# Two-layer graph attention: the scores of the next pair directly behind attend

## What was changed

TensorE issues the scores of the pair after this one directly behind attend of the pair before this one, ahead of the projection and of the last three matmuls of values; the scores of the first pair stand ahead of the loop. Attend writes the upper halves of the first two product banks of `acc` in every stage, and waits until the products' lower halves in these banks have been read. The seven products come in the order A11, S3, S2, A12, S1, S4, A22. VectorE and ScalarE follow: VectorE does the shift of the next pair's scores at the end of a slot and the residual at the start of the one after, ScalarE the exponentials ahead of the second save of the products. Some splits of x and of weights move too.

```diff
-        turned_banks(k):   acc[:, 0:2, :] if drained(k) else att[:, 2:4, :]
-        attended_banks(k): acc[:, 0:2, 0:2 * P] if drained(k) else att[:, 0:2, 0:2 * P]
+        turned_banks, attended_banks = att[:, 2:4, :], acc[:, 0:2, HALF:2 * HALF]
...
             def attend(pair):
                 pe.wait_ge(v_saved, pair + 1)
                 pe.wait_ge(probsT_saved, pair + 1).then_inc(attend_begun, 1)
+                rounds = min(pair + 2 + PAIRS, ALL_PAIRS)
+                if plain((rounds - 1) // PAIRS):
+                    pe.wait_ge(plain_saved, 2 * plain_rounds(rounds))
+                else:
+                    pe.wait_ge(chain_saved, 4 * chained(rounds))
+                    pe.wait_ge(diff_done, 2 * chained(rounds))
...
+            def attend_and_score(pair):
+                if pair > 0:
+                    attend(pair - 1)
+                if pair + 1 < ALL_PAIRS:
+                    scores((pair + 1) // PAIRS, (pair + 1) % PAIRS)
...
             def slot(k, p):                                  # TensorE
-                scores(k, p)
                 if r is None:
-                    transpose_probs(pair - 1, k)
-                    attend(pair - 1, k)
-                    for half in range(2 if within else 0):
-                        values(group + within[0], half)
+                    transpose_probs(pair - 1)
...
                 elif within:
-                    for e in (A11, A12, S2, S3, S1):
+                    for e in (A11, S3, S2, A12):
                         product(r, e)
-                    if pair > 0:
-                        transpose_probs(pair - 1, k)
-                    values(group + within[0], 0)
-                    product(r, S4)
-                    if pair > 0:
-                        attend(pair - 1, k)
-                    values(group + within[0], 1)
-                    product(r, A22)
+                    transpose_probs(pair - 1)
+                    product(r, S1)
...
+                if within:
+                    values(group + within[0], 0)
+                    if r is not None and not plain(k + 1):
+                        product(r, S4)
+                        product(r, A22)
+                    values(group + within[0], 1, (0,))
+                attend_and_score(pair)
+                if within:
+                    values(group + within[0], 1, (1,))
+                if pair > 0:
+                    project(pair - 1)
...
             def slot(k, p):                                  # VectorE
-                shift_scores(pair)
+                if pair >= 2:
+                    residual(pair - 2)
+                sum_probs(pair)
...
                 if seven:
                     add_side(r)
+                normalise_probs(pair)
+                if seven:
+                    add_diff(r, 1)
                 if pair >= 2:
                     normalise(pair - 2)
-                if seven:
-                    add_diff(r, 1)
...
+                if transposed(k, p):
+                    transpose_x(k + 2, transposed(k, p))
                 if seven:
                     add_diff(r, 0)
...
+                if pair > 0:
+                    split_y(pair - 1)
+                if (k, p) in LATE:
+                    split_pair(*LATE[k, p])
+                if pair + 1 < ALL_PAIRS:
+                    shift_scores(pair + 1)
...
-                if pair > 0:
-                    residual(pair - 1)
```

More of the change, by code:

```diff
@@ L67, in x_order @@
         return B11, B12, B21, B22
+    if group == 1:
+        return B11, B12, B21, B22
     if plain(group):
@@ L72, in x_order @@
         return T2, T3, T1, T4, B11, B21, B12, B22
-    return B11, B21, T2, T3, T1, B22, T4, B12
+    return B11, B21, T2, T3, T1, T4, B22, B12
 X_COUNT = {}
@@ L114 @@
         (STAGES + 1, 0): (1, 2, SUMMED), (STAGES + 1, 1): (1, 3, SUMMED)}
-SUMS_FIRST = {(0, 1): (0, 2), (0, 3): (0, 3), (STAGES + 1, 0): (1, 3)}
-SUMS_LAST = {(STAGES, 1): (1, 0), (STAGES, 2): (1, 1), (STAGES, 3): (1, 2)}
+SUMS = {(0, 1): (0, 2), (0, 2): (0, 3), (STAGES, 1): (1, 0), (STAGES, 2): (1, 1), (STAGES, 3): (1, 2), (STAGES + 1, 0): (1, 3)}
 MIX_SLOT = (2, 1)
@@ L583, in plain_product, with values @@
                     last.then_inc(plain_half, 1)
-            def values(v, half):
+            def values(v, half, kks=(0, 1)):
                 group, t = v // PAIRS, v % PAIRS
@@ L598, in values @@
                     pe.wait_ge(v_saved, v)
-                if half == 0 and v == PAIRS * (MIX_SLOT[0] + 1) + MIX_SLOT[1] + 1:
+                if v == PAIRS * (MIX_SLOT[0] + 1) + MIX_SLOT[1] + 1:
                     pe.wait_ge(bias_out_done, 2)
                 bank = first_v_bank(v) if v < PAIRS else acc[:, 2, :]
-                for kk in range(2):
+                for kk in kks:
                     for i, (xs, w) in enumerate(((x_hi, wvp_hi), (x_lo, wvp_hi), (x_hi, wvp_lo))):
@@ L608, in values @@
                                                 stop=(half == 1 and kk == 1 and i == 2))
-                if half == 1:
+                if half == 1 and kks[-1] == 1:
                     last.then_inc(v_ready, 1)
@@ L616, in scores @@
                     pe.wait_ge(v_saved, PAIRS)
-                if (k, p) == (0, 1):
-                    pe.wait_ge(masked_done, 1)
+                if PAIRS * k + p > 0:
+                    pe.wait_ge(masked_done, PAIRS * k + p)
                 if p == 0:
@@ L640, in scores, with transpose_probs @@
                 last.then_inc(scores_ready, 1)
-            def transpose_probs(pair, k):
+            def transpose_probs(pair):
                 pe.wait_ge(probs_done, pair + 1)
-                if not drained(k):
-                    pe.wait_ge(masked_done, pair + 2)
-                banks = turned_banks(k)
+                pe.wait_ge(masked_done, min(pair + 2, ALL_PAIRS))
+                banks = turned_banks
                 for t in range(8):
@@ L652, in transpose_probs, with attend @@
                 last.then_inc(probsT_ready, 1)
-            def attend(pair, k):
+            def attend(pair):
                 pe.wait_ge(v_saved, pair + 1)
                 pe.wait_ge(probsT_saved, pair + 1).then_inc(attend_begun, 1)
-                banks = attended_banks(k)
+                rounds = min(pair + 2 + PAIRS, ALL_PAIRS)
[4 more added lines that the diff above has]
+                    pe.wait_ge(diff_done, 2 * chained(rounds))
+                banks = attended_banks
                 for c in range(2):
@@ L722, in slot @@
                     plain_product(r, 0, 1)
-                    if not within:
-                        transpose_probs(pair - 1, k)
+                    if pair > 0:
+                        transpose_probs(pair - 1)
                     plain_product(r, 1, 0)
-                    if within:
-                        if pair > 0:
-                            transpose_probs(pair - 1, k)
-                        values(group + within[0], 0)
-                    if pair > 0:
-                        attend(pair - 1, k)
                     plain_product(r, 1, 1)
-                    if within:
-                        values(group + within[0], 1)
                 elif within:
-                    for e in (A11, A12, S2, S3, S1):
+                    for e in (A11, S3, S2, A12):
                         product(r, e)
-                    if pair > 0:
-                        transpose_probs(pair - 1, k)
-                    values(group + within[0], 0)
-                    product(r, S4)
-                    if pair > 0:
-                        attend(pair - 1, k)
-                    values(group + within[0], 1)
-                    product(r, A22)
+                    transpose_probs(pair - 1)
+                    product(r, S1)
                 else:
-                    for e in (A11, A12, S2, S3):
+                    for e in (A11, S3, S2, A12, S1):
                         product(r, e)
-                    transpose_probs(pair - 1, k)
-                    product(r, S1)
-                    attend(pair - 1, k)
+                    transpose_probs(pair - 1)
                     product(r, S4)
                     product(r, A22)
+                if within:
[9 more added lines that the diff above has]
+                    project(pair - 1)
                 if (k, p) == MIX_SLOT:
@@ L757, in slot @@
                     mix_bias(1, acc[:, 2, :])
-                if pair > 0:
-                    project(pair - 1)
                 for t in behind:
@@ L762, in slot @@
                         values(group + t, half)
+            scores(0, 0)
             for k in range(2 * STAGES):
@@ L766, in _ @@
                     slot(k, p)
-            transpose_probs(ALL_PAIRS - 1, LAST + 1)
-            attend(ALL_PAIRS - 1, LAST + 1)
+            transpose_probs(ALL_PAIRS - 1)
+            attend(ALL_PAIRS - 1)
             project(ALL_PAIRS - 1)
@@ L891, in save_values, with save_probsT @@
                 last.then_inc(v_saved, 1)
-            def save_probsT(pair, k):
```

(79 more changed lines are left out.)

## What the kernel has to compute

```python
qkv = x @ Wqkv + bqkv                       # split by heads into q, k, v
scores = einsum('bhnd,bhmd->bhnm', q, k) * scale
scores = where(adj + eye > 0, scores, finfo.min)
attn = softmax(scores)
y = einsum('bhnm,bhmd->bhnd', attn, v)
x = layernorm(x + y @ Wproj + bproj)        # once for each layer
```

## Where the time went without the edit

| what | value |
|---|---|
| time, median of 3 | 1832.03 us |
| profiled execution, time | 1831.23 us |
| profiled execution, span | 1829.4 us |
| granted TensorE clock, share of full speed | 0.995 |
| TensorE matmul busy | 1781.3 us (97%) |
| VectorE busy | 1456.7 us (80%) |
| ScalarE busy | 899.8 us (49%) |
| GpSimd busy | 814.7 us (45%) |
| chain that ended last, TensorE's share | 93% |
| spacing of matmul starts in a steady run, 512 / 256 columns | 0.23 / 0.12 us |

### One profiled run, no edit

How to read it: one execution, slowest core, us unless ns; L and a number is a source line. 1 busy time by engine, 2 the same in 40 slices (tenths; PEclk the granted TensorE clock), 3 DMA queues, 4 the chain that set the end, 5 groups by cost and what they waited for, 6 DMA issues and landing times.

```text
span 1829.4 us, 58304 instructions
## 1 busy us (share of the span) xinstructions
PE 1781.3 (97%) x25572; PEld 1527.5 (84%) x25572; DVE 1456.7 (80%) x1965; ACT 899.8 (49%) x1689; POOL 814.7 (45%) x776
## 2 busy tenths in 40 slices
PE   7999999999999999999999999999999999999996
PEld 6678888888888888888777888888888888888885
DVE  4779887888887888887867878888878888878887
ACT  5444554555554555554444445544545544545532
POOL 2445543445543445532225545553445553435511
PEclk9999999999999999999999999999999999999999
DMA  9132212222112222122422322212222212222111
GB/s 219 37 82 59 72 52 65 59 71 60 48 54 66 59 67 64 44 58 60 121 72 65 76 60 64 60 40 62 71 60 59 65 37 65 68 63 59 48 42 42
DMA packets 124524, 118.63 MB, mean 65 GB/s; under 512 B 8816, under 2 KB 88688, under 8 KB 124272
## 3 DMA queue, kind: packets, MB, share of 16 engines
q1 hardware_dynamic: 123632, 113.85, 24.9%
q10 hardware_dynamic: 640, 1.05, 0.3%
HBM read 81.31 MB, written 33.55 MB: 63 GB/s over the span
## 4 chain that ended last, share of the span: by engine, by line
PE 93%; DVE 2%; ACT 2%; POOL 1%; issue 1%; DMA 0%; SPq 0%; POOLq 0%; ACTq 0%; DVEq 0%
PE acc L548 33%; PE acc L605 20%; PE acc L688 19%; PE att L650 6%; PE att L637 5%; PE att L667 5%; PE acc L577 4%; PE att L605 1%; DVE wqk_lo L1028 1%; ACT v_rows L890 1%; POOL x_in L1265 0%; ACT probsT L895 0%; ACT x_hi L851 0%; DMA x_in<-in_x 0%; DVE x_res L1099 0%
## 5 line engine op out<-in xcount | busy, mean ns | idle before, releaser
L548 PE MATMUL acc<-x_hi,wqk_hi 128*128 128x256 f32 x1568 | 474.2, 302 | 6.6 <-DVE x_res L1099 6.6
L876 ACT ACTIVATE partial<-acc,bias_qkv 128x256 f32<-128x256 f32 x336 | 159.8, 476 | 584.8 <-PE acc L548 584.8
L548 PE MATMUL acc<-x_lo,wqk_hi 128*128 128x256 f32 x1568 | 443.9, 283 | 0.0
L548 PE MATMUL acc<-x_hi,wqk_lo 128*128 128x256 f32 x1568 | 441.6, 282 | 0.0
L1236 POOL TENSOR_TENSOR var_eps<-mean_var,epsilon 128x1 f32<-128x1 f32 x128 | 24.7, 193 | 934.1 <-DVE mean_var L1105 934.1
L548 PEld LDWEIGHTS acc<-x_hi,wqk_hi 128*128 128x128 f32 x1568 | 296.1, 189 | 40.9 <-DVE wqk_lo L1028 6.7
L548 PEld LDWEIGHTS acc<-x_lo,wqk_hi 128*128 128x128 f32 x1568 | 296.4, 189 | 9.4
L548 PEld LDWEIGHTS acc<-x_hi,wqk_lo 128*128 128x128 f32 x1568 | 297.0, 189 | 0.0
L1099 DVE TENSOR_TENSOR x_res<-acc,x_res 128x512 f32<-128x512 f32 x128 | 88.3, 690 | 186.0 <-PE acc L688 185.7
L1079 DVE TENSOR_REDUCE row_sum<-probs 128x16 f32<-128x1024 f32 x128 | 155.2, 1213 | 82.4 <-ACT probs L901 82.1
L890 ACT ACTIVATE v_rows<-acc 64x256 f32<-64x256 f32 x496 | 187.9, 379 | 65.9 <-PE acc L605 61.5
(11 more groups left out here) (97 smaller groups left out, 3332.8 us busy)
## 6 DMA issues: line engine op xcount, KB each, us to landing
x_res<-in_x SPq DMA_DIRECT2D x64, 256.0 KB, 2.8
hidden<-x_res SPq DMA_DIRECT2D x64, 256.0 KB, 2.2
x_in<-hidden SPq DMA_DIRECT2D x64, 256.0 KB, 4.6
x_res<-hidden SPq DMA_DIRECT2D x64, 256.0 KB, 2.7
out<-x_res SPq DMA_DIRECT2D x64, 256.0 KB, 2.2
x_in<-in_x SPq DMA_DIRECT2D x60, 256.0 KB, 5.5
w_raw<-in_L_gnn_Wqkv SPq DMA_DIRECT2D x96, 64.0 KB, 2.0
w_raw<-in_L_gnn_Wqkv SPq DMA_DIRECT2D x16, 128.0 KB, 6.0
```

What stands on the lines that cost most here:

```text
L548: last = nc.tensor.matmul(bank, w[:, e, kk, P * j:P * (j + 1)], xs[:, e, kk, :], start=(e in (A11, A12, S3) and kk == 0 and i == 0), stop= ...
L876: nc.scalar.activation(partial[:, step, :], chain_bank, ACT.Identity, bias=bias).then_inc(chain_saved, 1)
```

## Timing with the edit

Slower: a run takes 3.7% more time than it did.

The changed kernel takes 1900.41 us (median of 4, 1894.41 to 1904.08) against 1832.3 us: a ratio of 1.037, interval 1.0342 to 1.0399. It is 68 us slower. The profiled execution took 1901.98 us, its span is 1900.2 us, its mean granted clock 0.973 (0.995 before).

The account below looks back on a forecast made before the run. TensorE, busy 97% of the span, was taken to bound the kernel. 1832 - 17 (shape changes) - 5 (last stage) + 7 (new ties) + about 5 (VectorE late) = 1822 us, range 1802 to 1845.

Parts of the forecast that it names:

- the number of matmuls stays: In TensorE's list: the count of matmuls is unchanged and only a change of matmul shape goes; no size of its own.
- One entry into small matmuls and one exit less: TensorE, scores directly behind attend: 0.1 to 0.2 us saved in each of about 125 slots, 12 to 25 us.
- The new ties: Projection waits for VectorE's split of y, attend for the last add from the products' banks: 0.1 us each, 7 us together.
- slots in which VectorE is late: Allowance for slots where VectorE is late: about 5 us added to the time.
- VectorE's closed loop: Attend's add behind VectorE's work, split behind attend: 14.2 against 13.7 us in half the slots, near 1845 us; held less likely.
- The last stage: Values between transposes and attend cover a 1.2 us wait three times; with earlier scores at the end, 5 us saved.

## Afterwards

### Why the prediction was wrong

The prediction said 1822 us, faster, from durations of matmuls; the kernel took 1900.4 us, 68 us more than before.

- *The main cause, which the prediction did not have:* TensorE ran out of instructions. Its instruction stream comes in blocks of 256 (16 KB); attend and scores, 64 tiny matmuls and 64 weight loads each, are 256 instructions and now run back to back in 1.63 us (0.79 and 0.84). At the end of a block TensorE stood still 24 times, mostly for about 2 us, until the next block had come. Before half of these pauses the block had been run through in under 3 us; before the other half it had lasted longer, but the transfer of the next one had begun late, so that too little work was left to cover it. Behind 15 of the pauses its clock ran at the lower level, mostly for some 3 us. The 24 slots with such a pause are 62.3 us longer than before. With scores of half as many instructions the cost of the change fell from 68 to 12 us (1868.3 against 1856.4 us of the kernel before with the same scores); with three matmuls, 0.7 us, put between attend and scores the pauses halved, from 41.4 to 20.3 us.
- *The step that failed* is "the number of matmuls stays", from which it followed that TensorE's own work could only shrink. The time of each instruction was summed, and their delivery stood at nothing in the sum: 128 matmuls now run in 1.63 us, where before 64 in 0.84 us were always followed by longer ones.
- *One entry into small matmuls and one exit less, 0.1 to 0.2 us a slot:* right in kind, too small. A quiet slot went from 13.72 to 13.41 us, by 0.31.
- *The new ties, 7 us for both, and 5 us for slots in which VectorE is late:* mis-sized. The projection's wait for the low part of y grew from 8.9 to 18.0 us, nearly all in the first and last stages of a layer; attend's wait for VectorE's last add, which did not exist before, took 16.5 us. That is 25.6 us more where 12 had been allowed.
- *VectorE's closed loop* (attend waits for VectorE's last add of a slot, VectorE's later work for attend), named as the strongest way to slower: it is there, in one of the two slots of a stage that it named. The first slot of a stage took about 14.2 us as forecast, the second mostly 13.4. With the add moved ahead of VectorE's transposes of x the kernel took 1878.2 us: 22 us of the 68, part of it by a clock that was low for 79 us in place of 103. Its price, about 31 us less savings elsewhere, was of the right size; it was not what made the kernel slow.
- *The last stage*, 5 us of gain from matmuls put between transposes and attend: attend's waits for transposed probabilities shrank (from 7.5 us in all to 3.4), but the stretch behind the last attend is 2 us longer. No gain.

Not taken apart by any run are the slots at the ends of the layers, 13.4 us longer. The load of the next x was a candidate for what makes blocks late; with its bytes cut to a sixteenth the pauses stayed (40 us, 1896.9 us in all).

Open is why the transfer of a block sometimes begins late. In 10 of the 24 pauses it began 0.9 to 1.6 us after the block before had been entered, as it does mostly. In 12 it began 0.9 to 1.1 us after attend did, however long after the block had been entered (1.9 to 7.1 us); in 2 it fits neither. That looks as if a wait in TensorE's own list held back the request, but no run isolated it. Attend's wait for the add is hardly what does it: with that wait cut to 1.8 us, 11 of 28 pauses still had a late transfer that began 0.9 to 1.0 us after attend. Late transfers are in the kernel before too (26 of 202 transfers began over 2 us after their block was entered), but there only one of them led to a pause, of 0.4 us.

### What to carry to other kernels

Before small matmuls are packed together, count their instructions, not only their time: here 256 in 1.63 us often ran out before the refill came, 128 in 0.84 us between longer matmuls did not. Let slow instructions stand between such groups (0.7 us of them halved the pauses here, and did not end them), or form the group from fewer, larger matmuls, if these don't themselves cost more (here 0.2 us a slot). Pauses called "issue" in the middle of a group without a wait, at a fixed count of instructions, are the sign of it. And where an engine is made to wait for the last entry of another's list (attend for the add), put that entry ahead of what nobody waits for.

### What the runs showed of the hardware

- *Refill of TensorE's instructions.* In the trace of the changed kernel the transfer for a block mostly starts about 1 us after the block before is entered (median 1.05 us), lasts about 1.1 us, and the block's first instruction ran at the earliest 2.3 us after the transfer's start. By these, a block that is to hide its successor must last about 3.4 us (an estimate, 1.05 + 2.3), but only if the transfer starts at its usual time. The shortest block of the kernel before lasted 4.4 us; after the change 23 of some 200 lasted under 3.5 us, the shortest 1.5, and 12 of them ended in a pause of about 0.8 us or more; in 10 of the others the transfer had begun before the block was entered. The other 12 pauses stand behind blocks of 3.5 to 9.0 us for which the transfer of the successor began 3.2 to 7.1 us after the entry. The Trainium skill's page "Runtime: NRT & Kernel Launch", section "Instruction fetch mechanics", states blocks of 16 KiB, 256 instructions, fetched while the block before runs, at a cost that is mostly hidden. The trace agrees on the size (16.4 KB, 256); that the cost is hidden holds for the kernel before (0.4 us of pauses) and not for the changed one (41.4 us).
- *The clock after a pause.* Behind a pause of 1.82 us the granted clock was 0.50 for 3.1 us. The clock fell at 15 of 24 such pauses (58 us at the lower level); with the pauses made shorter (18, with 20.3 us in place of 41.4) it fell at one of them, and the time at the lower level in all was 40 us in place of 103.
- *Wide scores are slower.* 32 matmuls with 128 stationary columns took 0.2 us a slot more than 64 with 64, each of 64 moving columns (slots of 13.93 against 13.72 us).
